# Ternary weights made during the convolution stage, and the convolution's result stored as rows

### What does this kernel compute?

```python
h0 = concat([s4_kernel_rows(x), mlp(x_txt)], axis=1)          # 16 x (256 image + 128 text) rows of 512
h1 = h0 + ssd(layernorm(h0))                                   # scan over chunks of 64
h2 = h1 + bit_linear(silu(bit_linear(h1n, gate_w)) * bit_linear(h1n, val_w), out_w)
...
def bit_linear(x, w, b):                                       # x rounded to 8 bits first
    gamma_w = clip(mean(abs(w)), 1e-5)
    w_dq = clip(round(w / gamma_w), -1, 1) * gamma_w           # the ternary weights
    return einsum('bsd,hd->bsh', x_dq, w_dq) + b
...
def _weight_quant(w):                                          # qkv_w (1536x512) and proj_w (512x512)
    scale = 1 / clip(mean(abs(w)), 1e-5)
    return clip(round(w * scale), -1, 1) / scale
# then linear attention with these weights, and a mixture of experts
```

### What was edited?

A new class makes all five ternary matrices on ScalarE during the convolution, in 34 pieces of 768 or 1024 columns. The pieces are loaded once for the sums while VectorE makes its tables, and again, from group 8 on, to be rounded, reduced to a sign, and stored in DRAM as bf16. The convolution's two matmul operands change places, so that the result has positions as rows; they are stored to DRAM (`h0`), with the text rows, and the scan loads `h` from there. The gated layer and attention load bf16 weights.

```diff
+    def load_early(self, act, i):
+        if i < self.n:
+            if i >= 4:
+                act.wait_ge(self.summed, i - 3)
+            act.dma_start(self.shaped(self.early[i % 4], i), self.pieces[i][1]).then_inc(self.early_loaded[i % 4], 16)
+
+    def sum_up(self, act, i):
+        if i < self.n:
+            act.wait_ge(self.early_loaded[i % 4], 16 * (i // 4 + 1))
+            if i >= 2:
+                act.wait_ge(self.summed, i - 1)
+            act.activation(self.junk[:, i % 2, 0:self.width(i)], self.early[i % 4][:, 0:self.width(i)], ACT.Abs,
+                           accum_out=self.sums[:, i:i + 1]).then_inc(self.summed, 1)
+
+    def load_late(self, act, i):
+        if 0 <= i < self.n:
+            if i >= 4:
+                act.wait_ge(self.signed, i - 3)
+            act.dma_start(self.shaped(self.late[i % 4][0], i), self.pieces[i][1]).then_inc(self.late_loaded[i % 4], 16)
+
+    def round_off(self, act, i):
+        if 0 <= i < self.n:
+            n, raw = self.pieces[i][0], self.late[i % 4][0][:, 0:self.width(i)]
+            if i == 0:
+                act.wait_ge(self.inv_ready, 1)
+                act.wait_ge(self.set, 3)
+            act.wait_ge(self.late_loaded[i % 4], 16 * (i // 4 + 1))
+            act.activation(raw, raw, ACT.Identity, bias=self.magic[:, 0:1], scale=self.inv[:, n:n + 1]).then_inc(self.rounded, 1)
+
+    def sign(self, act, i):
+        if 0 <= i < self.n:
+            act.wait_ge(self.rounded, i + 1)
+            if i >= 4:
+                act.wait_ge(self.stored[i % 4], 16 * (i // 4))
+            act.activation(self.late[i % 4][1][:, 0:self.width(i)], self.late[i % 4][0][:, 0:self.width(i)], ACT.Sign,
+                           bias=self.magic[:, 1:2]).then_inc(self.signed, 1)
+
+    def store(self, act, i):
+        if 0 <= i < self.n:
+            act.wait_ge(self.signed, i + 1)
+            act.dma_start(self.pieces[i][2], self.late[i % 4][1][:, 0:self.width(i)]).then_inc(self.stored[i % 4], 16)
+
+    def quantise(self, act, i):
+        self.round_off(act, i)
+        self.sign(act, i - 1)
+        self.store(act, i - 2)
+        self.load_late(act, i + 2)
...
+            def step(g, u):
+                sp.wait_ge(k_copied, g + 1)
+                group = rows[:, bass.ds(g * HG, HG), :].rearrange("c (q two) (l n) -> two l c q n", two=2, l=L1)
+                for two in range(2):
+                    for l in range(L1):
+                        at = 64 * two + 16 * l
+                        sp.dma_start(group[two, l], kept[at:at + 16, u]).then_inc(stored[u], 16)
+            with sp.Fori(0, GROUPS // 2) as i:
+                for u in range(2):
+                    step(2 * i + u, u)
...
+            for i in range(4):
+                ternary.load_early(act, i)
+            for b in range(B):
+                txt.row_copy(act, b)
+                for i in (3 * b, 3 * b + 1, 3 * b + 2):
+                    ternary.sum_up(act, i)
+                    if i:
+                        ternary.load_early(act, i + 3)
+
+            def step(g, u, lap):
                 act.wait_ge(k_ready, g + 1)
-                act.activation(hT[:, :, :, bass.ds(g * HG, HG)],
-                               psK[u][:, :].rearrange("p (h l c) -> p c l h", h=HG, l=L1), ACT.Copy)\
-                   .then_inc(k_copied, 1)
-            with act.Fori(0, GROUPS // 2) as i:
-                for u in range(2):
-                    step(2 * i + u, u)
+                if lap is not None:
+                    act.wait_ge(stored[u], 16 * 2 * L1 * lap)
+                act.activation(kept[:, u].rearrange("p q n -> p (q n)"), psK[u][:, :], ACT.Copy).then_inc(k_copied, 1)
+            done = -1
+            for g in range(GROUPS):
+                step(g, g % 2, g // 2 if g >= 2 else None)
+                if g == 0:
+                    act.wait_ge(tables, 1)
+                    for i in range(2):
+                        ternary.load_late(act, i)
+                if g >= FIXED:
+                    upto = (ternary.n + 2) * (g - FIXED + 1) // (GROUPS - FIXED)
+                    while done + 1 < upto:
+                        done += 1
+                        ternary.quantise(act, done)
+            ternary.finish(act)
...
-                for h in range(HG):
-                    o = psK[u][:, h * 64:h * 64 + 64]
-                    r = wa[:, u, h].rearrange("p l c -> p (l c)")
-                    pe.matmul(o, v1[:, u, h, :], r, start=True, stop=False)
-                    last = pe.matmul(o, v2[:, u, h, :], r, start=False, stop=True)
+                for q in range(HG // 2):
+                    for v, begin in ((v1, True), (v2, False)):
+                        for two in range(2):
+                            h = 2 * q + two
+                            last = pe.matmul(psK[u][64 * two:64 * two + 64, L0 * q:L0 * q + L0],
+                                             wa[:, u, h].rearrange("p l c -> p (l c)"), v[:, u, h, :],
+                                             start=begin, stop=not begin)
                 last.then_inc(k_ready, 1)
-            for g in range(2):
-                step(g, g, True)
-            with pe.Fori(1, GROUPS // 2) as i:
+            for g in range(FIXED):
+                step(g, g % 2, g < 2)
+                if g == FIXED - 2:
+                    ternary.means(pe, txt.psR[0])
+            with pe.Fori(FIXED // 2, GROUPS // 2) as i:
...
-                step(g, g, True)
-            with dve.Fori(1, GROUPS // 2) as i:
+            for g in range(FIXED):
+                step(g, g % 2, g < 2)
+                if g == FIXED - 3:
+                    ternary.totals(dve)
+                if g == FIXED - 1:
+                    ternary.inverses(dve, txt.psR[0])
+            with dve.Fori(FIXED // 2, GROUPS // 2) as i:
...
                 pool.tensor_tensor(rstd[:, s.slot(d, 2), :], ve[:, s.slot(d, 2), :], mhalf[:, :], ALU.pow).then_inc(rstd_ready, 1)
                 if s.live(d - 6):
                     pool.wait_ge(result_ready, s.t(d - 5))
-                pool.tensor_tensor(hb[:, s.slot(d, 6), :], h[:, s.slot(d, 2), :], orow[:, :], ALU.add).then_inc(hb_ready, 1)
+                pool.wait_ge(xn_ready, s.t(d + 1))
+                pool.tensor_tensor(hb[:, s.slot(d, 6), :], h[:, s.slot(d, 3), :], orow[:, :], ALU.add).then_inc(hb_ready, 1)
...
-            def h_copy(s, d):
-                act.wait_ge(h_in_psum, s.t(d + 1))
-                if s.live(d - 2):
-                    act.wait_ge(xn_ready, s.t(d - 1))
-                    act.wait_ge(hb_ready, s.t(d - 1))
-                act.activation(h[:, s.slot(d, 2), :], T0[:, :], ACT.Copy).then_inc(h_copied, 1)
...
                 p = s.slot(d, 2)
-                dve.wait_ge(h_copied, s.t(d + 1))
-                dve.bn_stats(st[:, :], h[:, p, :])
+                dve.wait_ge(h_loaded[s.slot(d, 3)], 16 * (s.lap(d, 3) + 1))
+                dve.bn_stats(st[:, :], h[:, s.slot(d, 3), :])
...
-            def h_rows(s, d):
-                k = s.slot(d, 3)
-                pe.wait_ge(tile_loaded[k], 16 * (s.lap(d, 3) + 1))
-                if s.live(d - 1) and not (s.static and s.c == 0 and d == 1):
-                    if s.live(d - 2):
-                        pe.wait_ge(proj_copied, s.t(d - 1))
-                        pe.wait_ge(dA_ready, s.t(d - 1))
-                if s.static and s.c == 0 and d == 1:
-                    pe.wait_ge(h_copied, 1)
-                if k < 2:
-                    for l in range(KB):
-                        last = pe.transpose(T0[:, P * l:P * l + P], hTt[:, k, l, :], ident[:, :])
-                else:
-                    last = pe.matmul(T0[:, :], txs[:, :], w3b[:, :], start=True, stop=True)
-                last.then_inc(h_in_psum, 1)
...
-                if s.live(3) and (not s.static or s.c >= 0):
-                    sp.wait_ge(h_in_psum, s.t(1))
-                    load(s, 3)
+                if s.live(5):
+                    sp.wait_ge(xn_ready, s.t(3))
+                    sp.wait_ge(hb_ready, s.t(3))
+                    load(s, 5)
...
-def quantise_weights(nc, mem, tag, jobs, early):
...
+            tables = before.enter_context(nc.Block())
+
+            @tables.sync
+            def _(sp):
+                load_constants(sp)
+                for n, dst in enumerate((gq, vq, oq)):
+                    for i in range(4):
+                        k = dst.shape[1] // 4
+                        sp.dma_start(dst[:, k * i:k * i + k, :].rearrange("p k n -> p (k n)"), ternary[n][:, 2048 * i:2048 * i + 2048])\
+                          .then_inc(w_loaded[n], 16)
+
+            @tables.vector
+            def _(dve):
+                dve.tensor_copy(gam_w[:, 0:3], gammas[:, 0:3])
+                bias_parts(dve)
...
+        w_loaded = sem("w_loaded")
+        with nc.Block() as tables:
+            @tables.sync
+            def _(sp):
+                load_constants(sp)
+                for k in range(KB):
```

(184 more changed lines are left out.)

134 lines of the change are left out of this document (16 added, 118 removed).

### Where does the old version spend its time?

How to read it: one execution, slowest core, us unless ns; L and a number is a source line. 1 busy time by engine, 2 the same in 40 slices (tenths; PEclk the granted TensorE clock), 3 DMA queues, 4 the chain that set the end, 5 groups by cost and what they waited for, 6 DMA issues and landing times. The chain is left out here.

```text
span 3762.1 us, 67324 instructions
## 1 busy us (share of the span) xinstructions
PE 3177.4 (84%) x23439; PEld 1978.6 (53%) x23440; DVE 2257.3 (60%) x4288; ACT 1358.5 (36%) x2527; POOL 1400.5 (37%) x1501
## 2 busy tenths in 40 slices
PE   1997999999899945999999399999999457379899
PEld 0995555555555522444444166666666457234444
DVE  8664555565556568999997466666665655612122
ACT  0002433444344443777777233333332621011111
POOL 0003444454444404666665011111111011756565
PEclk6556999999999967999999699999999555689999
DMA  1001000000000040111110211111110456245455
GB/s 63 0 0 37 22 21 19 27 19 27 19 21 24 21 158 28 43 42 39 42 42 28 104 38 52 52 49 52 51 35 28 134 180 223 105 156 195 165 197 171
DMA packets 125838, 256.55 MB, mean 68 GB/s; under 512 B 21915, under 2 KB 42027, under 8 KB 122479
## 3 DMA queue, kind: packets, MB, share of 16 engines
q1 hardware_dynamic: 99960, 170.44, 13.2%
q0 software_dynamic: 25664, 82.99, 6.7%
HBM read 147.86 MB, written 100.27 MB: 66 GB/s over the span
## 5 line engine op out<-in xcount | busy, mean ns | idle before, releaser
L2611 PE MATMUL exp_ps<-expert_weights,exp_xT 128*128 x880 | 399.4, 597 | 1.6 <-ACT exp_xT L2563 1.6
L1075 POOL TENSOR_TENSOR ffn_val<-ffn_val,ffn_gate 128x512 f32<-128x512 f32 x192 | 244.1, 1271 | 193.9 <-DVE ffn_val L1190 167.4
L2585 DVE SCALAR_TENSOR_TENSOR exp_result<-exp_ps,gates_of_places,exp_row_pair 128x512 f32<-128x512 f32 x110 | 82.6, 751 | 348.7 <-PE exp_ps L2611 348.7
L780 PEld LDWEIGHTS ssd_ps<-ssd_x_dt,ssd_mixing_matrix 64*64 64x64 f32 x6144 | 205.1, 136 | 164.9 <-issue 164.7
L453 POOL TENSOR_TENSOR ssd_dA_steps<-ssd_dA,ssd_causal 128x2048 f32<-128x2048 f32 x48 | 187.7, 3911 | 258.4 <-DVE ssd_dA L591 258.4
L1767 PE MATMUL att_ps<-att_x_parts,att_qkv_ternary 128*128 128x384 bf16 x1536 | 271.3, 327 | 2.8 <-DVE att_x_parts L1629 2.5
L2611 PEld LDWEIGHTS exp_ps<-expert_weights,exp_xT 128*128 128x128 f32 x880 | 159.6, 191 | 161.3 <-issue 161.3
L2563 ACT ACTIVATE exp_xT<-exp_ps 128x512 f32<-128x512 f32 x110 | 65.7, 597 | 481.4 <-PE exp_ps L2601 481.4
L780 PE MATMUL ssd_ps<-ssd_x_dt,ssd_mixing_matrix 64*64 64x16 f32 x6144 | 232.9, 209 | 0.0
L771 PE MATMUL ssd_ps<-ssd_out_wT,ssd_YT 128*128 128x512 f32 x384 | 217.7, 651 | 9.0 <-DVE ssd_mixing_matrix L619 8.3
L209 PE MATMUL tok_ps<-tok_Wa,tok_V 128*128 128x64 f32 x512 | 162.4, 421 | 68.7 <-DVE tok_Wa L315 68.7
(11 more groups left out here) (398 smaller groups left out, 6909.1 us busy)
## 6 DMA issues: line engine op xcount, KB each, us to landing
h<-ssd_result SPq DMA_DIRECT2D x48, 256.0 KB, 2.1
ffn_h<-h SPq DMA_DIRECT2D x48, 256.0 KB, 2.6
h<-ffn_result SPq DMA_DIRECT2D x48, 256.0 KB, 2.0
att_h<-h SPq DMA_DIRECT2D x16, 768.0 KB, 6.2
att_h_again<-h SPq DMA_DIRECT2D x16, 768.0 KB, 5.0
first_rows<-att_result SPq DMA_DIRECT2D x48, 256.0 KB, 2.1
rt_h<-first_rows SPq DMA_DIRECT2D x48, 256.0 KB, 3.9
first_rows<-rt_xn SPq DMA_DIRECT2D x48, 256.0 KB, 2.0
```

What stands on the lines that cost most here:

```text
L780: last = pe.matmul(PY[r, HD * hh:HD * hh + HD], M[r, hh, :], xdt[r, p, HD * hh:HD * hh + HD], start=True, stop=True)
L1075: tt(vp[:, s.slot(0, 2), c], vp[:, s.slot(0, 2), c], gp[:, c], ALU.mult).then_inc(product_ready, 1)
L2611: last = pe.matmul(Y[s.slot()][:, :], xT[:, s.slot(0, 2), k, :], wall[:, k, bass.ds(e, 1), :].rearrange("p a n -> p (a n)"), start=(k == 0 ...
```

### How long did it take before?

| part of the span | what the trace shows |
|---|---|
| 0 to 80 us | VectorE makes tables; from 20 us on TensorE does nothing and the DMA engines carry nothing |
| 80 to 307 us | the convolution's groups, granted clock 0.50 |
| 340 to 1356 us | the scan; in 20 us of it TensorE is busy 18.6 us, at clock 1.00 |
| 1356 to 1440 us | the gated layer's start: VectorE 18.51, 17.75 and 16.46 us busy in the three stretches of 20 us from 1380 us |
| 2075 to 2135 us | attention's start: DMA at 228 GB/s from 2080 to 2100 us, VectorE 16.71 us busy from 2100 to 2120 us |
| 128x128 turning matmuls in the scan (L699) | 116 take 17.4 us |
| image tile turned (L688) | 76 matmuls, four a tile, take 12.5 us |
| ScalarE's pass over a piece of 1024 (L874) | 24 take 25.1 us, 1048 ns each |
| the convolution's copy (L187) | 597 ns each |

### Did it help?

Slower: a run takes 1.4% more time than it did.

The changed kernel takes 3807.30 us (median of 4 runs, 3799.91 to 3822.73) against 3758.32 us of the kernel before (4 runs): a ratio of 1.0135, with a 95% interval from 1.0097 to 1.0172. It is slower. The forecast was 3760 us, 8 times in 10 between 3680 and 3860 us. The profiled execution took 3805.23 us with a span of 3803.5 us. By the first and the last matmul of each stage the two traces divide as follows. For the gated layer and attention the first matmul is the first one on a tile of rows; the sums for the weight scales before it count as gap.

What follows compares the result with a forecast made beforehand. The time was taken as the sum of four stages, each with its own limit: 3754 - 35 (convolution) + 106 (scan) - 40 (gated layer's start) - 25 (attention's start) = 3760 us, 8 times in 10 between 3680 and 3860 us.

Steps and rivals of the forecast that it cites:

- The wait's chain: In the scan, xn, GpSimd's add, x_dt_decay and its matmul follow one another; the matmul comes 3 us later.
- The scan's sum: In the scan, the later matmul costs net 2.2 us a tile over 48 tiles, 106 us more.
- The turning work removed from the scan: The scan loses TensorE's turning of h, 1.1 us for a text tile and 0.7 us for an image tile.
- The convolution: TensorE's clock rises, ScalarE sets the pace from group 8 at about 5.7 us a group; stage ends some 35 us earlier.
- The starts of the later stages: The gated layer's start loses 40 us after the new loads, attention's start 25 us.
- The way to slower that was named: Convolution's clock stays at half with 64 output columns; a group takes 8.5 to 9.6 us, kernel ends near 3860 us.

### Why the forecast came near, and where it was wrong

The measured outcome, 1.35% slower, has one main cause: a single added wait in the scan. GpSimd waits for the normalised rows xn before it adds the bias to h, and the x_dt_decay that TensorE needs stands behind that add. With only this wait taken out of the changed kernel it takes 3587.47 us, 0.953 of the kernel before; with only this wait put into the kernel before, that one rises from 3764.32 to 3954.94 us. Without the wait the change would have been a gain of almost 5%. The add itself reads h and not xn.

**The wait's chain: right, a little too long.** The forecast said that xn, the add, x_dt_decay and its matmul would follow one another and the matmul would come 3 us later. TensorE's idle time ahead of it went from 1.50 us (1.40 us in the changed kernel without the wait) to 3.93 us, about 2.5 us more. It also said that the mixing pieces would take 0.7 us once GpSimd stood still; they take 0.69 us.

**The scan's sum: a term was missing.** The forecast was 2.2 us a tile more, 106 us; the scan grew by 167.1 us, 3.5 us a tile. What was left out is TensorE's clock after a longer gap. In the changed kernel it fell to 0.50 just after TensorE had begun again and stayed there for about 3.4 us, with the mean over the scan 0.89 against 0.95. With three matmuls of no use put into the gap, the matmul that needs x_dt_decay starts no sooner (4.01 us from the first of them), yet the scan takes 1109.3 us instead of 1202.6 us. So work at half clock costs 93.3 us, 1.9 us a tile, and the remaining 1109.3 - 997.1 = 112.2 us of the wait's price are the gap itself, 2.3 us a tile. The split is not exact, since the matmuls of no use also remove some half clock that the scan without the wait has (mean clock 0.94 there). Comparing the scan with and without the wait directly, TensorE does the same 8544 instructions in 998.1 us and in 920.1 us, 78 us more, and idles 127 us more. By either split the term left out is 78 to 93 us, 1.6 to 1.9 us a tile. The forecast spoke of the clock for the convolution and never asked after it here.

**The turning work removed from the scan: the size fits.** It was put at 0.7 us for an image tile and 1.1 us for a text tile, 0.8 us on average. Without the wait, the scan is 1035.5 - 997.1 = 38.4 us shorter than before, 0.80 us a tile. No run takes the turning out alone, so that it gives all of this is not shown.

**The convolution: right in kind, half the size.** The forecast was that turning the two operands would let the clock rise, that ScalarE would then set the pace, and that the stage would end 35 us earlier. The stage's last matmul came 77.5 us earlier, of which 13.7 us went back before the scan's first matmul. With the operands put back, and all the quantising left in, the stage took as long as before the change, at clock 0.50. So the turned operands give all of it. The clock did rise, for a reason that no run separates, and TensorE does wait for ScalarE's copy. Two numbers were wrong. A group was put at 5.7 us, by adding a copy, 1.5 pieces and a reserve for issues and waits on ScalarE; it takes 4.5 us from 160 us on, with VectorE, ScalarE and the DMA engines all nearly full. ScalarE is busy 16.8 of 20 us, 3.8 us a group, as the copy and the pieces had been priced, so the reserve of some 2 us was the part that was too large. And the matmuls were put at 0.15 us apiece, 4.8 us a group; a group's 32 matmuls take 1.97 us at full clock, as this row of the changed kernel's timeline has it (32 counts instructions, two for each product in f32):
```profile
191.23 1.97 PE L389 MATMUL tok_ps<-tok_V,tok_Wa 128*64 128x128 f32 x32 [2.05 <-ACT tok_K L356]
```
The two halves of a pair write to different halves of the result's partitions. The Trainium skill, "TensorE: Matmul & The Clock Gate", section "Why this matters for your kernels", says that outputs at different partitions of PSUM use distinct column groups and run concurrently. The trace fits: 1.97 / 32 = 62 ns each, where a 128x128 turning matmul in the scan takes 17.4 / 116 = 150 ns. The weights loaded are half as wide as well, 64 columns and not 128, and no run tells the two apart.

**The starts of the later stages: right, one too low.** The gated layer's gap shrank by 53.8 us (forecast 40) and attention's by 22.5 us (forecast 25). VectorE's 52 us of passes over the weights are gone there, and the gap fell by as much, so the bf16 loads cost nothing that can be seen.

**The sum.** The measured 3807.30 us lies within the stated 3680 to 3860 us, and that is in part luck, because the errors had both signs: the scan 61 us more than forecast, the convolution and its handover 29 us less, the two gaps 11 us less, and attention 15 us more, which had not been forecast. With the scan's error alone the change would have cost 6 + 61 = 67 us, where the two traces differ by 41 us.

**The way to slower that was named did not occur.** It was that the convolution's clock would stay at half with 64 output columns in use, and a group take 8.5 to 9.6 us. The clock there was 0.84 to 0.91 from 160 us on. The price was wrong too: a group that ran almost wholly at half clock (0.53 granted) took 3.63 us, less than the 4.5 us that ScalarE's pace gives it. So it is the cheaper matmuls that freed the stage, and by this one group it would have ended about as early with the clock at half; no run shows that.

### What carries over to other kernels?

A wait put on an engine that is half idle can cost more than all the work that the change removes, if something on the busiest engine's path stands behind it in that engine's fixed order. Read such a wait along the order: what ends it, what is queued behind it, and who needs that. Ask also whether the instruction needs it: here the add reads h, and the `rstd` just ahead of it on GpSimd already comes after the load of h. When it leaves TensorE idle for several microseconds a tile, look at the granted clock in fine windows after the gap, since here work at half clock came to 78 to 93 us beside 112 to 127 us for the gaps themselves.

### What did the runs show of the hardware beyond the forecast?

- The clock falls late. In the changed kernel TensorE idled from 796.0 to 800.0 us at clock 1.00 and the clock was 0.50 from 801 us, when matmuls ran again. What it costs is useful work after the gap: TensorE was busy 998.1 us in the scan of the changed kernel and 920.1 us for the same instructions in the scan without the wait.
- TensorE can be busy without a break and stay at half clock: 200 us of 128x128 weight loads with 64 streamed columns each ran at 0.50 (939 matmuls from 94 to 294 us of the kernel before). With the operands turned the same engine, busy 11.4 of 20 us, was granted 0.84 to 0.91. What makes the difference was not tested.
- Once in each turn of the scan's loop of six tiles TensorE stops for "issue", that is without waiting for anything that the profile shows, some 3.4 us in the changed kernel (17.0 us in 5 stops). In the run with filler work the clock fell at such a stop too, which accounts for part of what is missing to 1.00.
- Attention took 804.5, 803.2 and 800.1 us in the changed kernel, in it without the wait and with the operands put back, but 788.2 us with the filler, and 789.3 and 786.2 us in the kernel before and in that with the wait. The three slow ones show 8.1 to 9.3 us of "issue" stops, four or five of them in attention at the products of queries and keys; the others show none at that line. The stops are about half to three quarters of the difference. The filler changes nothing in attention but where its instructions lie in the program. Each kernel has only one trace, so it is open whether that decides or chance from one execution to the next.
